# Latent attention heads: which engine sums the exponentials, and where VectorE's operands lie

## What was changed

GpSimd adds tiles 0 to 23 alone (`DIRECT = 12` key tiles) in heads 0 to 6, and VectorE does so in head 7. The exponentials of key tiles 12 to 15 are summed over the partitions by TensorE directly out of their slots into `misc`, four more matmuls for each of them, and `dsum` is gone. VectorE inverts in `misc` itself and multiplies `misc` by `osb`, so ScalarE's copy of `misc` is gone. The maxima `m` and their remainder lie in `misc` too. ScalarE takes both copies of the keys from the ring, VectorE forms the remainder out of the ring, and the ring's buffer is free only after that. The maxima run 10 tiles ahead (6 before), keys are made at tiles 13 and 17 (17 and 21), and the maxima are turned at tile 25 (29).

```diff
@@ parameters @@
-    AHEAD = 6
+    AHEAD = 10
     SUMS = 9
-    MAKE = (17, 21)
-    TURNED = 29
+    MAKE = (13, 17)
+    TURNED = 25
     LAG = 3
     INVERT = (11, 12, 13, 14)
-    BY_DVE = tuple(range(26, S))
+    DIRECT = 12
+    ADDS = DIRECT - 1
...
-        mx, m, mrest = st.sb("mx", [P, NT, 2]), st.sb("m", [P, NT]), st.sb("mrest", [P, NT])
+        mx = st.sb("mx", [P, NT, 2])
+        m, mrest = misc[:, P:P + NT], misc[:, P + NT:P + 2 * NT]
...
-        freed.update({place["keys", h, x]: (k_copied, 2 * h + x + 1) for h in range(MLA_H) for x in range(2)})
+        freed.update({place["keys", h, x]: (k_rest, 2 * h + x + 1) for h in range(MLA_H) for x in range(2)})
...
+        def sums_done(h):
+            return (added_last, 0) if h == LASTH else (added, ADDS * h)
+
         def taken(eng, p, h):
-            x = p % 2
-            shares, done = (by_dve, dve_added) if with_dve(h, p) else (by_pool, pool_added)
-            eng.wait_ge(done[x], sums_before(shares, x, h) + max(1, shares[h][x].index(p)))
+            if p // 2 < DIRECT:
+                done, base = sums_done(h)
+                eng.wait_ge(done[p % 2], base + max(1, p // 2))
...
+        def add_pair(eng, h, j, x):
+            done, base = sums_done(h)
+            eng.wait_ge(ex_done, S * h + 2 * j + x + 1)
+            if j > 1:
+                eng.wait_ge(done[x], base + j - 1)
+            so_far = slot(x, h)[:] if j == 1 else psum[h % 2][:, x, :]
+            eng.tensor_tensor(psum[h % 2][:, x, :], so_far, slot(2 * j + x, h)[:], ALU.add).then_inc(done[x], 1)
@@ gpsimd @@
-                for h in range(MLA_H):
+                for h in range(LASTH):
                     if h >= 2:
                         pool.wait_ge(z_done, h - 1)
-                    for n in range(1, NT):
+                    for j in range(1, DIRECT):
                         for x in range(2):
-                            if n < len(by_pool[h][x]):
-                                add(pool, psum[h % 2], by_pool, pool_added, n, x, h)
+                            add_pair(pool, h, j, x)
@@ tensor, product(h, j) @@
+                    if j == DIRECT:
+                        if h:
+                            pe.wait_ge(o_divided, h)
+                        if h + 1 < MLA_H:
+                            pe.wait_ge(m_copied, h + 2)
+                    at = [slot(2 * j + c // 2, h)[:, (c % 2) * CW:(c % 2 + 1) * CW] for c in range(NC)]
+                    if j >= DIRECT:
+                        for c in range(NC):
+                            pe.matmul(misc[DC * c:DC * (c + 1), :], Vt[:, 0, DC:2 * DC], at[c], start=(j == DIRECT), stop=False,
+                                      tile_position=(0, DC * c))
@@ tensor, denominators(h) @@
                     for c in range(NC):
-                        parts = [t for t, shares in sums if len(shares[h][c // 2]) > 1]
-                        for t in parts:
-                            ins = pe.matmul(misc[DC * c:DC * (c + 1), :], Vt[:, 0, DC:2 * DC],
-                                            t[:, c // 2, (c % 2) * CW:(c % 2 + 1) * CW],
-                                            start=t is parts[0], stop=t is parts[-1], tile_position=(0, DC * c))
+                        ins = pe.matmul(misc[DC * c:DC * (c + 1), :], Vt[:, 0, DC:2 * DC],
+                                        psum[h % 2][:, c // 2, (c % 2) * CW:(c % 2 + 1) * CW],
+                                        start=False, stop=True, tile_position=(0, DC * c))
@@ scalar, take_keys(h, pair) @@
+                    act.activation(rough_k[h % 2][0:TRIPLE, at], pair_of(("keys", h, pair))[0:TRIPLE, :], ACT.Identity).then_inc(k_rounded, 1)
                     act.activation(kh[h % 3][:, at], pair_of(("keys", h, pair))[:], ACT.Identity).then_inc(k_copied, 1)
-                    act.wait_ge(k_copied, n)
-                    act.activation(rough_k[h % 2][0:TRIPLE, at], kh[h % 3][0:TRIPLE, at], ACT.Identity).then_inc(k_rounded, 1)
@@ scalar, the loop @@
-                        if h and p == sums_at(h):
-                            act.wait_ge(z_done, h)
-                            act.wait_ge(o_divided, h - 1)
-                            act.activation(osb[1][:], misc[:], ACT.Identity).then_inc(z_copied, 1)
@@ vector @@
-                    dve.tensor_tensor(low, kh[h % 3][DC:KC, half_of(pair)], low, ALU.subtract).then_inc(k_rest, 1)
+                    dve.wait_ge(k_copied, 2 * h + pair + 1)
+                    dve.tensor_tensor(low, pair_of(("keys", h, pair))[DC:KC, :], low, ALU.subtract).then_inc(k_rest, 1)
...
-                def invert(h, piece, z):
-                    at = slice(piece * CW // 4, (piece + 1) * CW // 4)
-                    dve.reciprocal(osb[1][:, at], z[:, at]).then_inc(o_inverted, 1)
+                def invert(h, piece):
+                    at = misc[:, piece * CW // 4:(piece + 1) * CW // 4]
+                    dve.reciprocal(at, at).then_inc(o_inverted, 1)
...
-                    dve.tensor_tensor(osb[0][:], osb[0][:], osb[1][:], ALU.mult).then_inc(o_divided, 1)
+                    dve.tensor_tensor(osb[:], misc[:], osb[:], ALU.mult).then_inc(o_divided, 1)
...
-                        old_h, old_p = (S * h + p - LAG) // S, (S * h + p - LAG) % S
-                        if old_h >= 0 and with_dve(old_h, old_p):
-                            sum_late(old_h, old_p)
-                        if h + 2 < MLA_H and p - LAG in MAKE:
-                            rest_of_keys(h + 2, MAKE.index(p - LAG))
+                        if h == LASTH and LAG <= p < 2 * DIRECT + LAG and (p - LAG) // 2:
+                            add_pair(dve, h, (p - LAG) // 2, (p - LAG) % 2)
+                        if h + 2 < MLA_H and p - 1 in MAKE:
+                            rest_of_keys(h + 2, MAKE.index(p - 1))
```

More of the change, by code:

```diff
@@ L2339, in latent_head_loop @@
         psum = [st.sb(f"psum{i}", [P, 2, 2 * CW]) for i in range(2)]
-        dsum = st.sb("dsum", [P, 2, 2 * CW])
         pslot = [st.sb(f"p{i}", [P, 2 * CW]) for i in range(SLOTS)]
@@ L2343, in latent_head_loop @@
         tilt_parts = pslot[1][:].bitcast(BF16)[:, 0:MLA_H * PARTS].rearrange("p (h a t) -> p h a t", h=MLA_H, a=3)
-        osb = [st.sb(f"osb{i}", [P, CW]) for i in range(2)]
-        mx, m, mrest = st.sb("mx", [P, NT, 2]), st.sb("m", [P, NT]), st.sb("mrest", [P, NT])
+        osb = st.sb("osb", [P, CW])
+        mx = st.sb("mx", [P, NT, 2])
+        m, mrest = misc[:, P:P + NT], misc[:, P + NT:P + 2 * NT]
         mparts = st.sb("mparts", [P, P // NT, NT], BF16)
@@ L2350, in latent_head_loop @@
         (k_ready, k_copied, k_rounded, k_rest, sc_ready, ex_done, pv_done, z_done, mx_ready, mx_taken, m_split,
-         m_turned, m_copied, o_copied, z_copied, o_out, dve_done, dve_cleared) = (st.sem(n) for n in (
+         m_turned, m_copied, o_copied, o_out, dve_done, dve_cleared) = (st.sem(n) for n in (
              "k_ready", "k_copied", "k_rounded", "k_rest", "sc_ready", "ex_done", "pv_done", "z_done",
-             "mx_ready", "mx_taken", "m_split", "m_turned", "m_copied", "o_copied", "z_copied", "o_out", "dve_done", "dve_cleared"))
+             "mx_ready", "mx_taken", "m_split", "m_turned", "m_copied", "o_copied", "o_out", "dve_done", "dve_cleared"))
         tilt_ready, tilt_split_done, tilt_split, tilt_turned, tilt_scaled, tilt_copied = (st.sem(n) for n in (
@@ L2356, in latent_head_loop @@
         o_inverted, o_divided, o_late = st.sem("o_inverted"), st.sem("o_divided"), st.sem("o_late")
-        pool_added = [st.sem(f"pool_added{i}") for i in range(2)]
-        dve_added = [st.sem(f"dve_added{i}") for i in range(2)]
+        added = [st.sem(f"added{i}") for i in range(2)]
+        added_last = [st.sem(f"added_last{i}") for i in range(2)]
         def rows_of(h):
             return pc[h // 4][DC * (h % 4):DC * (h % 4 + 1), :]
[L2363 to L2376, removed]
         def slot(p, h):
             return pslot[(S * h + p) % SLOTS]
+        def sums_done(h):
+            return (added_last, 0) if h == LASTH else (added, ADDS * h)
         def taken(eng, p, h):
-            x = p % 2
-            shares, done = (by_dve, dve_added) if with_dve(h, p) else (by_pool, pool_added)
-            eng.wait_ge(done[x], sums_before(shares, x, h) + max(1, shares[h][x].index(p)))
+            if p // 2 < DIRECT:
+                done, base = sums_done(h)
+                eng.wait_ge(done[p % 2], base + max(1, p // 2))
         def maxima_at(h, p):
@@ L2436, in store @@
                         q = DC * c
-                        sp.dma_start(rows_of(h)[:, chunk(c)], osb[0][q:q + DC, :]).then_inc(o_out, 16)
+                        sp.dma_start(rows_of(h)[:, chunk(c)], osb[q:q + DC, :]).then_inc(o_out, 16)
                 def load_tilt(h):
@@ L2491, in turn_max @@
                     if h >= 2:
-                        pe.wait_ge(z_copied, h - 1)
+                        pe.wait_ge(o_divided, h - 1)
```

(56 more changed lines are left out.)

## The program it belongs to

```python
def _L1_attn_b_ref(h_t, W_DQ, b_DQ, ...):
    D_MODEL, N_HEADS, D_K, D_C, D_HR = (128, 8, 128, 32, 32)
    ...
    c_q = h_t @ W_DQ + b_DQ
    c_kv = h_t @ W_DKV + b_DKV
    q_c = (c_q @ W_UQ + b_UQ)...   # k_c, v_c from c_kv in the same way, 8 heads of 128
    q_r = (c_q @ W_QR + b_QR)...   # 8 heads of 32; k_r is shared by all heads
    q = jnp.concatenate([q_c, q_r], axis=-1)
    k = jnp.concatenate([k_c, k_r], axis=-1)
    scores = jnp.einsum('bhsd,bhtd->bhst', q, k) * scale
    attn = jax.nn.softmax(scores, axis=-1)
    o = jnp.einsum('bhst,bhtd->bhsd', attn, v_c)
    ...
    return o @ W_O + b_O
```

## The kernel as it stood

| | |
|---|---|
| time, median of 3 runs | 4424.98 us (4416.88 to 4426.57) |
| the profiled execution: its own time, its span | 4430.03 us, 4428.2 us |
| busy in the whole span: TensorE, VectorE, ScalarE, GpSimd | 81%, 70%, 57%, 28% |
| mean granted TensorE clock, whole span | 0.881 |
| scores of the latent heads, first and last start | 1157.0 to 1825.4 us |
| busy in 1330 to 1415 us: TensorE, VectorE, ScalarE, GpSimd | 67.78, 61.63, 37.36, 57.36 us of 85 |
| granted clock in 1330 to 1415 us | 0.86 |

### Profiler output for the unedited kernel

One profiled execution on the slowest core, in us unless ns is written; L12 is line 12 of the kernel. 1 busy time (PEld: TensorE's weight loads), 2 busy tenths in 40 slices (PEclk: granted clock), 3 DMA queues, 4 the chain that ended last, 5 costly groups with the idle time before them and its releaser, 6 DMA issues. The chain is left out here.

```text
span 4428.2 us, 84879 instructions
## 1 busy us (share of the span) xinstructions
PE 3597.8 (81%) x32357; PEld 1601.8 (36%) x32361; DVE 3120.5 (70%) x4379; ACT 2522.2 (57%) x4851; POOL 1220.2 (28%) x1196
## 2 busy tenths in 40 slices
PE   5769997744787877787999998868995789999957
PEld 4523333723121211332222222445664612222237
DVE  6567774467777777657999994534995489999933
ACT  3436665463244444432888887434543448888844
POOL 2610000522465666300000000034893500000016
PEclk7879999876788888786999999878997879999979
DMA  3221110200000000002000000050001120000012
GB/s 121 69 80 39 38 40 19 82 28 9 1 3 4 3 6 3 17 1 69 23 31 27 25 31 4 10 122 22 1 1 59 58 73 28 31 29 23 21 53 73
DMA packets 80790, 152.48 MB, mean 34 GB/s; under 512 B 20852, under 2 KB 47108, under 8 KB 79492
## 3 DMA queue, kind: packets, MB, share of 16 engines
q1 hardware_dynamic: 54768, 105.16, 7.4%
q0 software_dynamic: 12704, 22.97, 1.8%
q10 hardware_dynamic: 12916, 18.93, 1.3%
HBM read 103.76 MB, written 31.20 MB: 30 GB/s over the span
## 5 line engine op out<-in xcount | busy, mean ns | idle before, releaser
L1516 DVE TENSOR_REDUCE 55_heads_mx<-55_heads_mps 128x1 f32<-128x1024 f32 x512 | 602.4, 1219 | 49.3 <-PE 55_heads_mps L1366 46.6
L1516 DVE TENSOR_REDUCE 32_heads_mx<-32_heads_mps 128x1 f32<-128x1024 f32 x512 | 602.4, 1219 | 48.1 <-PE 32_heads_mps L1366 45.4
L1486 ACT ACTIVATE 55_heads_p<-55_heads_sps 128x512 f32<-128x512 f32 x1024 | 553.7, 596 | 86.7 <-PE 55_heads_sps L1392 83.3
L1486 ACT ACTIVATE 32_heads_p<-32_heads_sps 128x512 f32<-128x512 f32 x1024 | 553.7, 596 | 86.2 <-PE 32_heads_sps L1392 82.8
L2620 ACT ACTIVATE 21_latent_heads_p<-21_latent_heads_ring,1_latent_heads_tilt_bias 128x1024 f32<-128x1024 f32 x256 | 273.3, 1111 | 325.0 <-PE 21_latent_heads_ring L2508 317.5
L1516 DVE TENSOR_REDUCE 7_heads_mx<-7_heads_mps 128x1 f32<-128x1024 f32 (+7 forms) x384 | 333.5, 908 | 147.2 <-PE 7_heads_mps L1374 101.4
L2656 DVE TENSOR_REDUCE 21_latent_heads_mx<-21_latent_heads_ring 128x1 f32<-128x1024 f32 x256 | 305.7, 1217 | 177.0 <-PE 21_latent_heads_ring L2485 175.4
L2428 POOL TENSOR_TENSOR 21_latent_heads_psum<-21_latent_heads_psum,21_latent_heads_p 128x1024 f32<-128x1024 f32 x164 | 391.8, 2425 | 59.6 <-ACT 21_latent_heads_p L2620 58.4
L1486 ACT ACTIVATE 7_heads_p<-7_heads_sps 128x512 f32<-128x512 f32 (+3 forms) x640 | 308.1, 533 | 155.5 <-PE 7_heads_sps L1395 116.0
L1392 PE MATMUL 55_heads_sps<-51_head_rows_qs,51_head_rows_ks 123*32 123x512 bf16 x4096 | 314.4, 383 | 8.8 <-ACT 55_heads_p L1486 5.0
L1392 PE MATMUL 32_heads_sps<-30_head_rows_qs,30_head_rows_ks 123*32 123x512 bf16 x4096 | 314.4, 383 | 8.3 <-ACT 32_heads_p L1486 5.0
(11 more groups left out here) (1218 smaller groups left out, 6851.8 us busy)
## 6 DMA issues: line engine op xcount, KB each, us to landing
3_routed_experts<-in_L0f_experts SPq DMA_DIRECT2D x8, 514.0 KB
9_routed_experts<-in_L0f_experts SPq DMA_DIRECT2D x8, 514.0 KB, 7.2
50_routed_experts<-in_L3f_experts SPq DMA_DIRECT2D x8, 514.0 KB
57_routed_experts<-in_L3f_experts SPq DMA_DIRECT2D x8, 514.0 KB
38_hale_masks_qs<-scratch_q_parts SPq DMA_DIRECT2D x11, 288.0 KB
38_hale_masks_ks<-scratch_k_parts SPq DMA_DIRECT2D x33, 96.0 KB
yT<-scratch_results SPq DMA_DIRECT2D x12, 256.0 KB, 6.0
y<-scratch_results ACTq DMA_DIRECT2D x12, 256.0 KB, 6.8
```

The costliest lines, as they stand in the source:

```text
L1486: act.activation(pslot[x % PS][:, 0:CW - off], sps[e % SB][:, 0:CW - off], ACT.Exp, scale=SCALE / 2).then_inc(ex_done, 1)
L1516: dve.tensor_reduce(mx[h % 2][:, i, half:half + 1], mps[x % 2][:, 0:w], AX.X, ALU.max).then_inc(mx_taken, 1)
```

## Timing with the edit

Change in run time: -3.6%.

The kernel after took 4264.77 us (median of 4 runs, 4261.15 to 4268.02), the kernel before, with its runs beside these, 4425.77 us (4416.88 to 4432.40, 4 runs). The ratio is 0.9637, 95% interval 0.9618 to 0.9657: 161 us less.

The account below looks back on a forecast made before the run. TensorE was taken to pace the latent head loop, held up by VectorE maxima and DMA. Seven heads going from 88 to 69 us save 133 us, so 4425 - 133 gives about 4292 us, 8 in 10 between 4258 and 4332.

Parts of the forecast that it names:

- What bounds: Latent head loop: TensorE sets the pace; of 134.5 us idle before scores, 85.8 ended with VectorE maxima, 42.0 with DMA.
- One operand in PSUM ends the wait: VectorE in the latent heads: instructions reading one input from PSUM no longer wait while GpSimd adds.
- The strongest way to the other side: Latent heads: PSUM-plus-SBUF instructions still wait, banks and matmuls cost some 4 us a head; about 4440 us, slower 0.03.
- What waits: VectorE instructions with two SBUF inputs wait while GpSimd adds: multiply 11.7 us median, 14.0 at most; a key remainder 14.54.
- The schedule hides the 42 us of DMA: Latent heads: turning the maxima four tiles earlier hides 42 us of DMA, counted within the period.
- The head after, 69 us: One head after the change: 57.3 us of score tiles, 7 of key passes, 3.2 of denominator matmuls, 67.5; taken as 69.
- The 20 denominator matmuls: TensorE in each head: 20 instead of 8, at 0.16 us each, 3.2 us.
- The held key banks: Two key passes of a head, bank held until the remainder: an estimated 7 us added.
- the 1.5 us that were added for GpSimd: Head period taken as 69 us rather than 67.5, because GpSimd's 66 to 67 us is nearly a second bound.
- GpSimd as nearly a second bound: GpSimd's 22 additions, 53.4 us, must end before exponential 29; with six more tiles 66 to 67 us a head.
- The sum: Seven heads times (88 - 69) us save 133; 88 was the period read from reciprocals of heads 0 to 6.
- The last head, forecast to stay: Last head, VectorE doing all 22 additions without GpSimd beside it: stays near its 54 us.

## Looking back

### Why the prediction was right, and where its terms were off

The forecast was 4292 us (4258 to 4332); measured were 4264.77.

The main cause: in the kernel before some VectorE instructions that read SBUF waited for GpSimd's back-to-back additions, so in each of heads 0 to 6 one of them, mostly the quotient's multiply, took 11.7 to 14.5 us. TensorE, out of banks, stood with it (9.4 us in head 2) and went on at a lower granted clock (0.50 in the 10 us behind that gap). With only the operands of quotient, key remainders and maxima moved to PSUM, the kernel before took 4325.8 us instead of 4422.5. With one of them, the quotient's, put back into SBUF and nothing else changed the kernel after took 4322.4 us instead of 4264.8. What the remainders and the maxima bring each by itself was not measured. What runs as well in the 161 us: the new schedule, worth 46 us on top of the moved operands, and the new sums, 11 to 15.

Only VectorE instructions that read an SBUF operand took far longer than their shortest, and not all of those: a reciprocal from SBUF to SBUF took 0.94 us in the midst of GpSimd's additions. The Trainium skill, "SBUF — State Buffer", section "SBUF: two separate sides", names what the two engines meet at: a port pair that VectorE and GpSimd share, which a VectorE operation with two SBUF inputs needs when GpSimd reads SBUF; a cast can need it too. By that the trace agrees in which instructions wait: the multiply with two SBUF inputs did, and so did a cast with one (11.65 us). It does not agree in how long. The Trainium skill has the second one blocked until the first instruction finishes, which would be one addition of 2.36 us, and a multiply waited for nearly five: it started at 1369.05 us in a run of 14 additions from 1347.81 to 1380.20 and ended 0.55 us after the run.

Step by step:

- What bounds: that TensorE paces the loop and loses 85.8 us to VectorE's maxima and 42.0 us to the DMA of the turned maxima was right; after the change TensorE waits 3.4 us for that DMA, and for maxima 2.3 us, all ahead of the first score.
- One operand in PSUM ends the wait: right. The multiply takes 0.69 us in all heads and the remainder 1.22, beside a GpSimd that is busier (50.9 of 68.7 us, before 57.4 of 90.4). The strongest way to the other side, that such an instruction waits just as before, is out. Its price, 4440 us, did not follow from its own terms either: some 4 us a head over seven heads on top of 4425 would be 4453.
- What waits: the prediction named instructions with two SBUF inputs, and of a head only the multiply or a remainder. That was too narrow, though it did not touch the sum, since the change moves all of them. With the quotient's operand alone in PSUM the kernel before lost 12 us only: a remainder 12.84 us long took over in heads 1 to 5, and in head 6 a cast of 16 elements per partition with one SBUF input, 11.65 us long.
- The schedule hides the 42 us of DMA: right only beside the moved operands. By itself it made 4415.2 us of 4422.5, no clear difference (ratio 0.9972 to 1.0000); on top of the moved operands it took 4325.8 to 4279.8 us (46 us by the medians, 50 by the ratios).
- The head after, 69 us: measured 67.1 to 68.7 in heads 1 to 5. That it came so close is in part luck, as three of its terms missed and made up for each other. The 20 denominator matmuls were put at 3.2 us a head, from 0.16 us for each record of the trace; each matmul leaves two records, and they take 42.6 us over 8 heads, 5.3 each. With those that read the slots done twice, the kernel after took 27 to 30 us more, so that time is on the path. The held key banks were put at 7 us a head with their passes; in the loop TensorE's wait for the remainders is 22.1 us and the passes' matmuls take 13.6, over six heads 3.7 and 2.3 a head: 6.0. The third is the 1.5 us that were added for GpSimd.
- GpSimd as nearly a second bound: its 22 additions take 50.9 us of a head (53.4 forecast), and up to head 5 they bound nothing. In the head from 1297.4 to 1366.1 us the last addition ends at 1351.4, and exponential 29, which needs the slot that it frees, starts at about 1356.0, 4.6 us later. Only in head 6, where TensorE has less to do, did ScalarE wait for them, five times and 4.9 us in all (us in total, times, longest us):

```profile
ACT 21_latent_heads_p L2608 <- POOL 21_latent_heads_psum L2417: 4.9, 5, 1.2
```

- The sum, and the terms that were mis-sized: seven heads at 88 - 69 us gave 133. Measured from the first score to the copy of head 6, the seven heads took 626.6 us before (1157.0 to 1783.6) and 474.3 after (1156.8 to 1631.1): 89.5 and 67.8 us each, 152 us saved. The period before had been read over a stretch that includes the faster start of the last head, and head 6 of the kernel after takes 60.5 us, as maxima that run ten tiles ahead leave it 22 of the 32 to do. The last head, forecast to stay, lost 4.6 us to its copy and 5.3 more behind it (the stores on ScalarE's queue start 10.4 us after the copy before and 5.1 after). These make 162 us. That they meet the 161 of the medians is no exact account: the two profiled executions differ by 169 us, so 7 of it lie outside the loop, and four executions of the kernel before spread over 16.
- The new sums (four key tiles on TensorE, the other additions on one engine at a time) brought little: the kernel before with the moved operands and the new schedule took 4279.8 us, 11 us more than the kernel after by the ratios (intervals 0.9639 to 0.9685 and 0.9618 to 0.9657), with middle heads as short as the full change has them.

### What to carry to other kernels

When one instruction is much longer than its own minimum (0.69 us to 14.0 here), look at what another engine does until it ends, and then at what stands next in line: a wait for an engine that does not pause is passed on, so mending one waiting instruction of several may bring little: here 12 us for the quotient's alone and 97 for all three kinds. Count such a stall with what follows it, the full ring behind it and the lower clock after it: in the head that was compared TensorE won back 14.5 us of standing and 7.2 us of busy time. Changes of schedule should be timed on top of the mended stall, since here the same four numbers were worth 7 us before it and 46 after.

### What the runs showed of the hardware that was not expected

- A VectorE instruction that starts while GpSimd adds float32 tiles in SBUF without a break can wait until the run of additions ends, not for the one in progress: in heads 0 to 6 of the kernel before 11.70 to 14.54 us each, in the other kernels 8.7 to 15.0, beside runs of 14 to 22 additions, 32 to 51 us long. It is not always so. With only the schedule changed, four small ones in a row waited 2.26 to 2.37 us each, one addition, beside a run of five. In the last head of the kernel before a multiply took 2.84 us in a run of nine, and there GpSimd's additions took 3.2 us each. What makes the difference is open and was not tried.
- Among those that waited is a float32 to bfloat16 cast of 128x16 from SBUF to SBUF: 11.65 us once, 1.9 to 2.4 us in most other heads, 0.17 at its shortest. With its input in PSUM it took 0.17 each time. Reciprocals from SBUF (at most 0.96 us) and reductions from SBUF (0.19) never waited.
- GpSimd itself was slowed far less: its additions take 2.36 us in the median before and after. In the kernel before some took longer, up to 3.34 us, most of all in the last head beside VectorE's own additions; in the kernel after, where the two never add in the same head, the longest of GpSimd's took 2.41.
